# One block for shared and routed experts, 16-bit one-hots read in pairs, and a later place for the exponentials

**Trace summary.** How to read it: one execution, slowest core, us unless ns; L and a number is a source line. 1 busy time by engine, 2 the same in 40 slices (tenths; PEclk the granted TensorE clock), 3 DMA queues, 4 the chain that set the end, 5 groups by cost and what they waited for, 6 DMA issues and landing times. The chain is left out here.

```text
span 1695.5 us, 34364 instructions
## 1 busy us (share of the span) xinstructions
PE 1438.1 (85%) x11642; PEld 983.7 (58%) x11642; DVE 1301.5 (77%) x2889; ACT 879.2 (52%) x1436; POOL 403.3 (24%) x654
## 2 busy tenths in 40 slices
PE   4577988999877888888878888888999799999992
PEld 3233356677764555555545555555755588888882
DVE  7989678777868999999989999999782134443337
ACT  6312311211127999989889999999321133333330
POOL 0023013322324311111111111111017634444440
PEclk9699989999998999999999999999999999999996
DMA  4130399001026999999999999999223275587768
GB/s 124 72 127 0 75 303 108 14 13 20 14 72 144 169 177 187 175 186 177 190 151 198 174 197 176 196 161 168 73 93 146 102 234 173 172 263 232 263 213 251
DMA packets 546238, 253.52 MB, mean 150 GB/s; under 512 B 465553, under 2 KB 529170, under 8 KB 544690
## 3 DMA queue, kind: packets, MB, share of 16 engines
q1 hardware_dynamic: 520482, 222.84, 64.0%
q0 software_dynamic: 8976, 24.65, 3.8%
q10 hardware_dynamic: 16640, 4.20, 1.5%
HBM read 131.47 MB, written 59.10 MB: 112 GB/s over the span
## 5 line engine op out<-in xcount | busy, mean ns | idle before, releaser
L1292 DVE TENSOR_SCALAR_CACHE_REDUCE c_scores<-c_psS,c_sq 128x1024 f32<-128x1024 f32 x256 | 313.9, 1279 | 14.5 <-PE c_psS L1096 14.1
L1292 DVE TENSOR_SCALAR_CACHE_REDUCE ctxT<-c_psS,c_sq 128x1024 f32<-128x1024 f32 x256 | 313.3, 1276 | 2.4 <-ACT c_counts L1260 1.4
L1096 PE MATMUL c_psS<-c_kh,c_qh 48*128 48x512 bf16 x1024 | 201.6, 395 | 106.3 <-DVE c_scores L1292 55.1
L1260 ACT ACTIVATE c_counts<-ctxT,c_row 128x2048 int16<-128x2048 f32 x128 | 255.7, 1998 | 18.8 <-DMA c_countsD<-c_counts 14.3
L1260 ACT ACTIVATE c_counts<-c_scores,c_row 128x2048 int16<-128x2048 f32 x128 | 255.7, 1998 | 10.4 <-DMA c_countsD<-c_counts 7.1
L1125 PE MATMUL c_psO<-c_countsD,c_vh 128*32 128x128 f16 x3072 | 214.4, 220 | 0.0
L1191 POOL TENSOR_SCALAR c_row<-c_row 128x1 f32<-128x1 f32 x256 | 73.9, 289 | 545.8 <-DVE c_scores L1292 281.4
L1857 PE MATMUL d_psH<-d_colsT,d_wide 128*128 128x128 f32 x1476 | 185.2, 276 | 0.1
L1125 PEld LDWEIGHTS c_psO<-c_countsD,c_vh 128*32 128x32 f16 x3072 | 183.6, 97 | 0.0
L1937 DVE TENSOR_TENSOR d_b_hidden<-d_b_gate,d_psH 128x128 f32<-128x128 f32 x123 | 35.4, 288 | 180.9 <-ACT d_b_gate L1914 180.9
L1857 PEld LDWEIGHTS d_psH<-d_colsT,d_wide 128*128 128x128 f32 x1476 | 173.4, 188 | 0.6 <-issue 0.5
(11 more groups left out here) (273 smaller groups left out, 2255.7 us busy)
## 6 DMA issues: line engine op xcount, KB each, us to landing
d_wide<-in_wide_d SPq DMA_DIRECT2D x123, 624.0 KB
d_xn_all<-sorted_x SPq DMA_DIRECT2D x123, 130.0 KB, 3.7
sorted_x<-zeros SPq DMA_DIRECT2D x1, 15744.0 KB, 62.3
ctxT<-sorted_y SPq DMA_DIRECT2D x16, 512.0 KB
c_qh<-c_qT SPq DMA_DIRECT2D x14, 384.0 KB, 5.5
keys<-pk_packed ACTq DMA_DIRECT2D x16, 256.0 KB, 3.3
c_qT<-c_staged SPq DMA_DIRECT2D x16, 256.0 KB, 2.9
c_countsD<-c_counts SPq DMA_TRANSPOSE x256, 4.2
```

Source lines behind the costliest of these rows:

```text
L1096: nc.tensor.matmul(psS[:, half, r * BLK:(r + 1) * BLK], qh[rows, q, u, i * P:(i + 1) * P], kh[rows, q, u, half * BLK:(half + 1) * BLK], st ...
L1260: nc.scalar.activation(counts[:, j % RING, :], score_row(j), ACT.Exp, bias=row[:, j % RING, 2:3], scale=-1.0, accum_out=sums[:, q, place:p ...
L1292: nc.vector.tensor_scalar(score_row(j)[:, half * HALFW:(half + 1) * HALFW], psS[:, half, :], sq[:, q, i, u:u + 1], None, ALU.mult, ALU.min ...
```

**Starting point.**

| what | value |
| --- | --- |
| time, median of 3 runs (lowest, highest) | 1695.84 us (1694.85, 1697.18) |
| the profiled execution: its time, its span | 1697.28 us, 1695.5 us |
| busy share of the span: PE, DVE, ACT, POOL | 85%, 77%, 52%, 24% |
| the shared block's first matmul; its last addition into resid ends | 1235.28 us; 1345.37 us |
| the two subtractions at the end of the first block (L1474, L1475) | 0.29 us and 1.15 us, the second from 1233.81 |
| the first shared product on DVE (L1598) | starts at 1243.64 us |
| slot numbers ready (L1739) | 1264.38 us |
| DVE on 60 elements: 16-bit sum (L1704), 32-bit difference (L1726) | 190 ns, 209 ns |
| ACT: a table load, the exponentials of the logits | 1.28 us, 1.00 us |
| a load of 130 KB of sorted rows, from issue to landing (median) | 3.7 us |
| granted PE clock in 1350 to 1355, 1355 to 1360, 1360 to 1370 us | 0.50, 0.58, 1.00 of full |

**Task.**

```python
def _L1_ffn_ref(hidden_states, gate_w, shared_gate_w, w13, w2, se_gate_up_w, se_down_w):
    TOP_K = 4
    E, H = gate_w.shape            # 60, 256
    I = w2.shape[2]                # 176
    x = hidden_states.reshape(-1, H)
    M = x.shape[0]                 # 2048
    gu = x @ se_gate_up_w.T
    I_sh = se_down_w.shape[1]      # 704
    shared = jax.nn.silu(gu[:, :I_sh]) * gu[:, I_sh:] @ se_down_w.T
    shared = shared * jax.nn.sigmoid(x @ shared_gate_w.T)
    logits = x @ gate_w.T
    probs = jax.nn.softmax(logits.astype(jnp.float32), axis=-1)
    weights, sel = jax.lax.top_k(probs, TOP_K)
    cw = jnp.zeros((M, E), jnp.float32).at[jnp.arange(M)[:, None], sel].add(weights)

    def step(acc, ews):
        w13_e, w2_e, cw_e = ews
        gu_e = x @ w13_e.T
        h = jax.nn.silu(gu_e[:, :I]) * gu_e[:, I:]
        return (acc + cw_e[:, None] * (h @ w2_e.T), None)
    sparse, _ = jax.lax.scan(step, jnp.zeros((M, H), jnp.float32), (w13, w2, cw.T))
    return (shared + sparse).reshape(orig_shape)
```

**Change tried.** The second and third block become one: what each engine did in the second is now a function that it runs at the start of the third. The routed experts' PSUM tiles become views of the shared expert's. SyncE issues all 16 first row loads in a row, GpSimd no longer waits for the end of its scatters, and TensorE and VectorE wait for the shared additions. The one-hots go to a new 16-bit table; iota and the choices are 16-bit, the choices stored twice each so that the comparison reads both operands in pairs. The two subtractions of the greatest logit move from the first block to a piece after the shared expert's fifth step, and the exponentials go before its sixth silu. `HIDDEN_AHEAD` falls from 4 to 3.

```diff
--- before.py
+++ after.py
@@ -1398,7 +1398,7 @@
         s[f"in{x}"], s[f"out{x}"] = sem(f"d_in{x}"), sem(f"d_out{x}")
 
     gates = sb("d_gates", [P, CH, LOG])
-    iota = sb("d_iota", [P, MOE])
+    iota = sb("d_iota", [P, MOE], BF16)
     block_no = sb("d_block_no", [P, 1])
     before = sb("d_before", [P, P], BF16)
     ones = sb("d_ones", [P, P], BF16)
@@ -1406,7 +1406,8 @@
     pr = sb("d_probs", [P, TILES, LOG])
     small = sb("d_small", [P, 3, TILES])
     top_i = sb("d_top_i", [P, TILES, 8], U32)
-    top_f = sb("d_top_f", [P, TILES, 8])
+    top_b = sb("d_top_b", [P, TILES, 8, 2], BF16)
+    hot = sb("d_hot", [P, TILES, MOE_TOP, MOE], BF16)
     chosen = sb("d_chosen", [P, TILES, MOE_TOP, MOE])
     mask = sb("d_mask", [P, TILES, MOE], BF16)
     earlier = sb("d_earlier", [P, TILES + 1, MOE], BF16)
@@ -1470,10 +1471,6 @@
                 link(nc.vector.max(top_l[:, i, :], logits[:, i, 0:MOE]))
                 last = nc.vector.max_index(top_i[:, i, :], top_l[:, i, :], logits[:, i, 0:MOE])
             link(last)
-            greatest = top_l[:, :, 0:1]
-            nc.vector.tensor_tensor(top[:, :, :], top_l[:, :, :], greatest.to_broadcast([P, TILES, 8]), ALU.subtract)
-            nc.vector.tensor_tensor(logits[:, :, 0:MOE], logits[:, :, 0:MOE], greatest.to_broadcast([P, TILES, MOE]),
-                                    ALU.subtract).then_inc(s["lready"], 1)
 
         @block.tensor
         def _(pe):
@@ -1548,7 +1545,7 @@
     HALF = TILES // 2
     LATE_TILES = BLK // P // 2
     LATE_STEPS = STEPS + SH_CHUNKS
-    HIDDEN_AHEAD = 4
+    HIDDEN_AHEAD = 3
     RANKED = 1
     SPARE = PER_BANK * MOE
     TOTALS = ((0, 0, BLK - SPARE), (1, BLK - SPARE, MOE))
@@ -1604,9 +1601,7 @@
                                                   shared_gate[:, i:i + 1], resid[:, i, :], ALU.mult, ALU.add)
         last.then_inc(s["added"], 1)
 
-    with nc.Block() as block:
-        @block.sync
-        def _(sp):
+    def shared_on_sync(sp):
             sp.wait_ge(s["expert_ready"], 1)
             sp.dma_start(expert_of, be_u[:, :]).then_inc(s["expert_moved"], 16)
             sp.wait_ge(s["expert_moved"], 16)
@@ -1616,11 +1611,10 @@
                 load_weights(sp, place(x, 0), x, True)
             sp.wait_ge(s["scattered"], 16 * HALF * MOE_TOP)
             sp.wait_ge(s["scattered_late"], 16 * HALF * MOE_TOP)
-            for n in range(ROWS_AHEAD):
+            for n in range(ROW_SLOTS):
                 load_rows(sp, n, place(n % SLOTS, n // SLOTS))
 
-        @block.gpsimd
-        def _(pool):
+    def shared_on_gpsimd(pool):
             link = counter(pool, g["pool_chain"], g["pool_steps"])
             pool.wait_ge(s["slots_ready"], 1)
             pool.wait_ge(g["zeroed"], 32)
@@ -1635,11 +1629,8 @@
                         c = i * MOE_TOP + k
                         nc.gpsimd.indirect_dma_start(out=scattered_rows, out_offset=bass.IndirectOffsetOnAxis(ap=slot_u[:, c:c + 1], axis=0),
                                                      in_=xn_all[:, i, :], in_offset=None).then_inc(sent, 16)
-            pool.wait_ge(s["scattered"], 16 * HALF * MOE_TOP)
-            pool.wait_ge(s["scattered_late"], 16 * HALF * MOE_TOP)
-
-        @block.tensor
-        def _(pe):
+
+    def shared_on_tensor(pe):
             pe.wait_ge(s["sw_in"], 16)
             for n in range(STEPS + 1):
                 if n < STEPS:
@@ -1660,23 +1651,32 @@
                         last = nc.tensor.matmul(ranks[:, bank, SPARE:SPARE + e1 - e0], ones[:, :], earlier[:, TILES, e0:e1], start=True, stop=True)
                     last.then_inc(s["ranked"], 1)
 
-        @block.scalar
-        def _(act):
-            act.wait_ge(s["lready"], 1)
-            nc.scalar.activation(pr[:, :, 0:MOE], logits[:, :, 0:MOE], ACT.Exp)
-            nc.scalar.activation(pr[:, :, MOE], logits[:, :, MOE], ACT.Exp, scale=-1.0)
-            nc.scalar.activation(top[:, :, :], top[:, :, :], ACT.Exp).then_inc(s["exp_done"], 1)
+    def shared_on_scalar(act):
             for n in range(STEPS):
+                if n == SH_CHUNKS - 1:
+                    act.wait_ge(s["lready"], 1)
+                    nc.scalar.activation(pr[:, :, 0:MOE], logits[:, :, 0:MOE], ACT.Exp)
+                    nc.scalar.activation(pr[:, :, MOE], logits[:, :, MOE], ACT.Exp, scale=-1.0)
+                    nc.scalar.activation(top[:, :, :], top[:, :, :], ACT.Exp).then_inc(s["exp_done"], 1)
                 shared_silu(act, n, psU[:, n % 2])
 
-        @block.vector
-        def _(dve):
+    def shared_on_vector(dve):
             link = counter(dve, g["dve_chain"], g["dve_steps"])
             wide_shape = [P, TILES, MOE]
 
             def one_hot(k):
-                return nc.vector.tensor_tensor(chosen[:, :, k, :], top_f[:, :, k:k + 1].to_broadcast(wide_shape),
-                                               iota[:, :].unsqueeze(1).to_broadcast(wide_shape), ALU.is_equal)
+                def by_twos(table):
+                    return table.rearrange("p i (e z) -> p i e z", z=2)
+
+                return nc.vector.tensor_tensor(by_twos(hot[:, :, k, :]),
+                                               by_twos(iota[:, :].unsqueeze(1).to_broadcast(wide_shape)),
+                                               top_b[:, :, k, :].unsqueeze(2).to_broadcast([P, TILES, MOE // 2, 2]), ALU.is_equal)
+
+            def differences():
+                greatest = top_l[:, :, 0:1]
+                nc.vector.tensor_tensor(top[:, :, :], top_l[:, :, :], greatest.to_broadcast([P, TILES, 8]), ALU.subtract)
+                nc.vector.tensor_tensor(logits[:, :, 0:MOE], logits[:, :, 0:MOE], greatest.to_broadcast([P, TILES, MOE]),
+                                        ALU.subtract).then_inc(s["lready"], 1)
 
             def probabilities():
                 dve.wait_ge(s["exp_done"], 1)
@@ -1688,7 +1688,7 @@
                 link(nc.vector.tensor_tensor(top[:, :, :], top[:, :, :], small[:, 1, :].unsqueeze(2).to_broadcast([P, TILES, 8]), ALU.mult))
 
             def one_hots():
-                link(nc.vector.tensor_copy(top_f[:, :, :], top_i[:, :, :]))
+                link(nc.vector.tensor_copy(top_b[:, :, :, :], top_i[:, :, :].unsqueeze(3).to_broadcast([P, TILES, 8, 2])))
                 dve.wait_ge(s["consts"], 1)
                 for k in range(MOE_TOP - 1):
                     last = one_hot(k)
@@ -1697,7 +1697,7 @@
             def masks():
                 link(one_hot(MOE_TOP - 1))
                 for k in range(1, MOE_TOP):
-                    link(nc.vector.tensor_tensor(mask[:, :, :], chosen[:, :, 0, :] if k == 1 else mask[:, :, :], chosen[:, :, k, :], ALU.add))
+                    link(nc.vector.tensor_tensor(mask[:, :, :], hot[:, :, 0, :] if k == 1 else mask[:, :, :], hot[:, :, k, :], ALU.add))
 
             def earlier_tiles():
                 for i in range(TILES):
@@ -1731,7 +1731,7 @@
                 link(nc.vector.tensor_tensor(slot_of[:, :, :], slot_of[:, :, :],
                                              blocks[:, 2, :].unsqueeze(1).to_broadcast(wide_shape), ALU.add))
                 for k in range(MOE_TOP):
-                    last = nc.vector.tensor_tensor(chosen[:, :, k, :], chosen[:, :, k, :], slot_of[:, :, :], ALU.mult)
+                    last = nc.vector.tensor_tensor(chosen[:, :, k, :], hot[:, :, k, :], slot_of[:, :, :], ALU.mult)
                 link(last)
 
             def rows_of_choices():
@@ -1747,12 +1747,11 @@
 
             one_hots()
             masks()
-            pieces = (earlier_tiles, blocks_of_experts, rows_of_tokens, rows_of_choices, probabilities)
+            pieces = (earlier_tiles, blocks_of_experts, rows_of_tokens, rows_of_choices, differences, probabilities)
             for n in range(STEPS + 1):
                 step(n)
                 if n < len(pieces):
                     pieces[n]()
-    sc.close()
 
 
     colsT = sb("d_colsT", [P, 2, CH, P])
@@ -1760,11 +1759,7 @@
     b_hidden = sb("d_b_hidden", [P, 2, P])
     b_rest = sb("d_b_rest", [64 + REST, 2, P])
     rows_out = sb("d_rows_out", [P, SLOTS, DIM])
-    sc = ctx.enter_context(ExitStack())
-    psX = sc.enter_context(nc.psum_tensor("d_psX", [P, 2, BLK], F32))
-    psH = sc.enter_context(nc.psum_tensor("d_psH", [P, 2, BLK], F32))
-    psY = sc.enter_context(nc.psum_tensor("d_psY", [P, 2, BLK], F32))
-    psS = sc.enter_context(nc.psum_tensor("d_psS", [P, 1, BLK], F32))
+    psX, psH, psY, psS = psU[:, 0], psU[:, 1], psD, ranks[:, 0:1, :]
     RING = 4
     results = g["ctxT"][:, :, :].rearrange("p c t -> p (c t)").rearrange("p (r k d) -> p r k d", r=RING, k=MOE_TOP)
     ring = [s[f"in{r}"] for r in range(RING)]
@@ -1779,6 +1774,7 @@
     with nc.Block() as block:
         @block.sync
         def _(sp):
+            shared_on_sync(sp)
             def next_loads(n, x, it, r, group, weights=True, rows=True):
 
                 if weights:
@@ -1789,8 +1785,6 @@
                     sp.wait_ge(left[y], (it - back) * 16 + 16)
```

(8 more changed lines are left out.)

**Forecast.** VectorE, then GpSimd's scatters, were taken to bound the first stretch, first row landing TensorE's routed start, VectorE the end. Gains 3.7 + 2.0 + 1.0 = 6.7 us from 1695.84 gave 1689.1 us, range 1686.0 to 1692.4.

**Outcome.** Change in run time: -0.45%.

| | before | changed |
| --- | --- | --- |
| time, median of 8 runs each | 1696.51 us | 1689.37 us |
| lowest to highest | 1694.47 to 1699.88 us | 1687.29 to 1691.60 us |
| span of the profiled execution | 1695.5 us | 1688.1 us |

The ratio is 0.9955, with a 95% interval of 0.9944 to 0.9967: faster by 7.1 us.

A forecast was written before the change was run, and what follows sets the result against it.

The forecast's parts named there:

- The 16-bit passes: VectorE before the slot numbers: seven passes over 960 elements become 16-bit, half a microsecond off each, 3.5 us together.
- The bound by silu: First shared product: silu moves by only 1.4 us and then bounds VectorE, so product, ranks, slots and scatters gain 3.7 us.
- The boundary: Shared to routed experts: without the barrier TensorE starts when the first row block lands, 3.7 us after issue; 2.0 us gained.
- The exponentials: ScalarE, moved with two table loads, about 4 us: delay one product into TensorE's slack of 10 us, cost 0.
- The tail: Kernel end, where VectorE is full: one combination earlier gives about 1.0 us.
- The 123 routed steps: Routed experts' steps between the boundary and the end: stay as they are.
- The way to a slower kernel: Merged programs cost each of 123 routed steps 0.09 us, 11 us together: about 1700 us; slower given 0.04.
- the first stretch: Shared block's start to slot numbers ready, VectorE almost without pause, GpSimd's 64 scatters following: 3.7 us gained.

**Why the prediction was right on the time, and where its steps missed.**

The kernel became 7.1 us faster (1696.51 to 1689.37 us, ratio 0.9955, 0.9944 to 0.9967); 1689.1 us was forecast. The main cause is that VectorE reaches the slot numbers, the rows to which tokens are scattered, 4.6 us sooner (26.2 instead of 30.8 us after the last index search, which ends the choice of experts). GpSimd's 64 scatters follow from there at an unchanged pace (84.7 us before and 84.8 after, to the first load of sorted rows), and the row loads, and TensorE behind them, wait for them. The second is the boundary between shared and routed experts, now gone, with 2.6 us in the traces compared; the third is that the combinations of expert results start one product sooner, 0.9 us.

**The 16-bit passes: right in size, by luck.** Half a microsecond off each of seven passes of VectorE (four one-hots, three mask sums, 960 elements each) was estimated, 3.5 us; they fell from 8.0 to 4.5 us. But the row it was drawn from, 19 ns less for a 16-bit sum of 60 elements (190 instead of 209 ns), scaled to 960 elements gives only 0.3 us each and 2.1 us in all. With the one-hots and mask sums alone in 32 bits again, the slot numbers came 3.7 us later. The Trainium skill, VectorE: DVE Perf Modes, section "What auto-detection actually checks", asks a two-source pass to have every tensor in 16 bits with a step of one for the engine's double-rate mode of such passes, 2x_1P. The trace agrees: the one-hot comparison, whose repeated operand was laid out in pairs, took 0.62 us instead of 1.12, and the product of the 16-bit table with a 32-bit one stayed at 1.09 us (4.37 for four, before and after).

**The bound by silu: missed.** VectorE's first shared product needs ScalarE's silu of TensorE's first up projection. The step said that this silu moves only by the 1.4 us of the two subtractions that left the first block, and then holds VectorE, so that 3.7 us are gained. Measured, silu started 4.45 us after the last index search instead of 7.34, 2.9 us sooner, was no bound, and 4.6 us were gained. What was left out is TensorE's clock. The subtractions had kept all engines at the end of their block, TensorE paused 2.34 us, its clock was granted at 0.50 (1.2 GHz) in the stretch that followed, and its first 16 matmuls took 8.80 us. With a pause of 1.16 us the clock stayed at 1.00 (2.4 GHz) and they took 7.11 us. Of the 2.9 us, 1.2 are the earlier start of the block (not 1.4) and 1.7 the faster matmuls ahead of silu. With only the subtractions put back the pause, the half clock and the 8.80 us returned and the slot numbers came 2.4 us later, twice the 1.2 us by which the block starts later. That the length of the pause decides is read from seven traces, two with the long pause and five with the short; no run varied it alone. The Trainium skill, TensorE: Matmul & The Clock Gate, section "What's actually happening", says that the slow clock is the default state and that activity releases it; the trace agrees as far as it goes: behind the longer pause the clock was 0.50 for a while and 1.00 again as the matmuls ran on, behind the shorter it stayed at 1.00.

The 16 bits and the move of the subtractions don't add up: undone one by one they cost 3.7 and 2.4 us, undone together (the kernel before) 4.6. The first product starts at the later of two chains, the masks on VectorE and the silu behind TensorE. Read off the runs, the move alone brings its start from 10.3 to 9.1 us after the last search, the 16 bits alone from 10.3 to 8.0, where silu holds it, and both to 5.7.

**The boundary: right mechanism, terms mis-sized.** It was said that, without the barrier between the blocks, TensorE would start when the first rows land, 3.7 us after their issue, 2.0 us sooner than before. They landed within 2.16 us, and the start, measured from that issue, came 3.6 us sooner (2.16 instead of 5.77 us behind it). The 3.7 us was a median over 123 loads; that most of them meet traffic from weights and results, and the first one little, is the likely reason, but no run tests it. Against this, the clock was said to stay cold behind the pause, and nothing was put down for that in the sum. It was cold, but it cost more than before: the second up projection took 2.55 us instead of 1.61, and 1.0 of the 3.6 us was gone by the third. The pause had been put at about 8 us and was 6.7. With the two blocks restored (1691.02 us, ratio to before 0.9963) the third up projection came 12.26 us after the first row load, as before (12.21), instead of 9.58. With the pause filled by 56 small matmuls the clock stayed at 1.00, that stretch fell to 6.71 us, and the kernel took 1686.37 us (ratio to before 0.9930, 0.9914 to 0.9947).

How much the clock takes is not a property of the change: four traced executions, of the changed kernel and of three variants that differ from it elsewhere, had no boundary and an unfilled pause, and they needed 9.58, 9.35, 9.50 and 7.86 us from the first row load to the third up projection. Against 12.2 and 12.3 us with the boundary, its removal is worth 2.6 to 4.4 us, and why the clock rose sooner in the last of these stays open.

**The exponentials: right, no cost seen.** They were moved behind VectorE's work on the slot numbers, with about 4 us of ScalarE, and put down as 0. One product waited 3.29 us for that detour, but TensorE still idled 6.71 us before the first rows, and from the slot numbers to the first row load it took 84.83 us after 84.72.

**The tail: right.** 1.0 us was forecast for starting the combinations one product sooner; from the first load of results to the end it took 39.9 us instead of 40.9, and with the old start restored 40.9 again, in one run.

**The 123 routed steps: right.** From the third up projection to the first load of results it took 293.5 us before, after, and in every run. The way to a slower kernel, a longer step from the merged programs, was not seen.

So the two misses, 0.9 us in the first stretch and 0.6 at the boundary, both made the forecast gain too small: 8.1 us in the changed stretches of the two traces against 6.7 forecast. The medians show 7.1. The stages ahead of the change wander by almost 6 us from execution to execution (the last index search starts between 1228.7 and 1234.5 us), which is enough for that difference. That the forecast time lies within 0.3 us of the median is therefore partly luck: its terms were off by more.

**What to carry to other kernels.**

A block's end costs more than its barrier where TensorE pauses: price the pause by the clock granted behind it, as two subtractions of 1.4 us cost 2.4 us here when they lengthened such a pause. When a product waits for the later of two chains, write down both arrival times before and after a change; the worth of each part depends on whether the other is done. For the first transfer after a quiet moment don't take the median landing time of a busy loop, and measure small gains in distances between rows of the trace when the stages ahead wander by more than the gain.

**What was not expected of the hardware.**

- A pause of TensorE of 2.34 us was followed by a granted clock of 0.50, one of 1.16 us by 1.00, after the same work, in two and five traces; the first 16 matmuls took 8.80 and 7.11 us.
- The first routed up projections took 2.90 and 1.61, 2.90 and 2.55, or 2.50 and 1.49 us behind pauses of 10.2, 6.7 and 6.6 us: almost the same pause, behind instructions that don't differ up to there, left TensorE at half clock for clearly different times.
- Beside transfers that kept the DMA engines 0.76 to 0.96 busy, matmuls ran at their normal pace (1.56 and 1.49 us for 12) as long as the clock was at 1.00.
- Of the loads of 130 KB the first after the scatters landed within 2.1 to 2.2 us of its issue in the five traces without a boundary, against a median of 3.7 us over all 123.
